# GpSimd computes a three-variance reciprocal square root; pipeline steps written out

## The diff under test

GpSimd raises `var` to the power -0.5 in one operation per step (`ALU.pow`, 128x6); VectorE only signals `ms_ready`, does its fillers, and waits for `root_ready`. The fillers hold at most five sort operations. GpSimd's window DMAs are dealt out: from step 15 on it first does the step's root and then issues seven windows. The hardware loop is gone on all engines, so that all 39 steps are written out and every wait is on a constant.

```diff
-        def piped(eng, step, loop_from=LOOP_FROM):
-            for i in range(FIRST, loop_from):
-                step(i, i % 2)
-            with eng.Fori(loop_from // 2, LOOP_TO // 2) as j:
-                step(2 * j, 0)
-                step(2 * j + 1, 1)
-            for i in range(LOOP_TO, END):
+        STEP_WINDOWS = 7
+        def piped(step):
+            for i in range(FIRST, END):
                 step(i, i % 2)
...
+            pool.memset(nhalf[:, :], -0.5).then_inc(s["zero_done"], 1)
...
-            pool.wait_ge(s["lists_stored"], 16)
-            pool.wait_ge(s["windows_ready"], 1)
-            for p in range(P):
-                pool.indirect_dma_start(...).then_inc(s["windows_in"], 16)
+            fetched = 0
+            for i in range(FIRST + 1, END):
+                if on(i, -1) or on(i, 2) or on(i, 4):
+                    pool.wait_ge(s["ms_ready"], i + 3)
+                    some(pool, s["rb_in_psum"], i - 2)
+                    nc.gpsimd.tensor_tensor(root[:, :], var[:, :], nhalf[:, :], ALU.pow).then_inc(s["root_ready"], 1)
+                if i <= COUNT_STEPS:
+                    continue
+                if fetched == 0:
+                    pool.wait_ge(s["lists_stored"], 16)
+                    pool.wait_ge(s["windows_ready"], 1)
+                for p in range(fetched, min(P, fetched + STEP_WINDOWS)):
+                    pool.indirect_dma_start(...).then_inc(s["windows_in"], 16)
+                fetched = min(P, fetched + STEP_WINDOWS)
...
-                fillers += [sort_found] * min(NEWTON_LINKS - len(fillers), max(0, sort_to - sort_n[0]))
+                fillers += [sort_found] * min(5, max(0, sort_to - sort_n[0]))
                 if on(i, -1) or on(i, 2) or on(i, 4):
-                    link("ms_ready", i + 3, last)
-                    if peeled:
-                        some(dve, s["rb_in_psum"], i - 2)
-                    rsqrt("newton", var[:, :], root[:, :], nhalf[:, :], newt[:, :], i + 1, fillers).then_inc(s["root_ready"], 1)
-                    dve.wait_ge(s["root_ready"], i + 2)
+                    last.then_inc(s["ms_ready"], 1)
                 else:
                     V.tensor_copy(newt[:, 0:1], var[:, 0:1]).then_inc(s["ms_ready"], 1)
-                    for filler in fillers:
-                        filler()
+                for filler in fillers:
+                    filler()
+                if on(i, -1) or on(i, 2) or on(i, 4):
+                    dve.wait_ge(s["root_ready"], i + 2)
```

More of the change, by code:

```diff
@@ L346, in build @@
         IDX_AFTER = ((1, 3, 0), (3, 4, 1), (4, 6, 2), (6, GROUPS // 2, None))
-        FIRST, LOOP_FROM, LOOP_TO, END = -2, 6, GRAPHS - 2, GRAPHS + 5
+        FIRST, END = -2, GRAPHS + 5
         COUNTED_BEFORE, COUNT_STEPS = 16, 14
@@ L446, in step @@
                     sp.dma_start(tab_t[bass.ds(i - 5, 1), :, :, :][0], tb[:, q, :, :]).then_inc(tb_stored[q], 16)
-            piped(sp, step)
+            piped(step)
             for p in range(2):
@@ L544, in _ @@
             alone(pool)
-            pool.wait_ge(s["lists_stored"], 16)
-            pool.wait_ge(s["windows_ready"], 1)
-            for p in range(P):
-                pool.indirect_dma_start(bk.bitcast(i32)[:, p * WINDOW:(p + 1) * WINDOW], None, lists,
-                                        bass.IndirectOffsetOnAxis(ap=window_at[:, p:p + 1], axis=0),
-                                        bounds_check=last_window, oob_is_err=False).then_inc(s["windows_in"], 16)
+            pool.wait_ge(s["zero_done"], 4)
+            fetched = 0
[10 more added lines that the diff above has]
+                for p in range(fetched, min(P, fetched + STEP_WINDOWS)):
+                    pool.indirect_dma_start(bk.bitcast(i32)[:, p * WINDOW:(p + 1) * WINDOW], None, lists,
+                                            bass.IndirectOffsetOnAxis(ap=window_at[:, p:p + 1], axis=0),
+                                            bounds_check=last_window, oob_is_err=False).then_inc(s["windows_in"], 16)
+                fetched = min(P, fetched + STEP_WINDOWS)
+            assert fetched == P
             last_source = pool.to_reg(M - 1)
@@ L680, in _ @@
             pe.wait_ge(s["iotas"], 6)
-            piped(pe, step, COUNT_STEPS + 2)
+            piped(step)
             obank = [bank_T[:, :], bank_A[:, :]]
@@ L896, in step @@
                     nc.scalar.activation(window_at[:, :], windows_bank, ACT.Identity, scale=0.5).then_inc(s["windows_ready"], 1)
-            piped(act, step, COUNT_STEPS + 2)
+            piped(step)
             obank = [bank_T[:, :], bank_A[:, :]]
@@ L1298, in step @@
                     mean_var("ln2", i - 2, tiles(i - 3), st2, mv2[:, q, :, :])
-            piped(dve, step, COUNT_STEPS + 2)
+            piped(step)
             def slink(ins):
```

## What the kernel has to compute

```python
def _layernorm(x, eps=1e-5):
    return (x - mean(x)) / sqrt(var(x) + eps)

xn  = _layernorm(x)                         # root 0: var of x
agg = eps * xn + adj @ xn
h   = agg @ W1 + b1                         # 128 -> 512
h   = silu(h * rsqrt(mean(h**2) + 1e-6) * rms_weight)   # root 1: mean square of h
x   = x + h @ W2 + b2                       # 512 -> 128
xn2 = _layernorm(x)                         # root 2: var of the new x
# router on xn2: attention over 524288 edges grouped by destination, softmax,
# per-node scores, top 2 of 4 experts; out = sum of gated gelu(xn2 @ We1) @ We2
out = x + ffn(xn2)
```

## Baseline

| | |
|---|---|
| time, median of 3 runs | 1101.46 us (1101.27 to 1101.98) |
| profiled execution, span from first to last instruction | 1099.2 us |
| busy, share of the span: PE, PEld (weight loads) | 72%, 60% |
| busy: DVE, ACT, POOL | 81%, 42%, 53% |
| mean granted TensorE clock | 0.803 |

### Its profile

The page is one execution under the profiler, slowest core; times in us unless marked ns, Lnnn a source line. Parts: engine busy times, 40 slices in busy tenths (PEclk is TensorE's granted clock), DMA queues, the critical chain, the costliest instruction groups (busy, mean ns, idle before and its releaser), DMA issues. The chain is left out here.

```text
span 1099.2 us, 17145 instructions
## 1 busy us (share of the span) xinstructions
PE 789.6 (72%) x4928; PEld 658.6 (60%) x4928; DVE 885.9 (81%) x2992; ACT 464.1 (42%) x1163; POOL 579.7 (53%) x529
## 2 busy tenths in 40 slices
PE   0002899999999988969999999999996203334323
PEld 0001788888888976857888888888885202121123
DVE  7999799977888877999699950488887788988388
ACT  1006899984555544534555555100001212525223
POOL 2000000007777761067777777888888777787400
PEclk9999788889999987988999999755555555665656
DMA  8000111112223112121222220000000112335401
GB/s 251 14 0 15 39 32 47 47 39 52 50 50 65 32 10 28 57 67 48 72 81 67 86 67 9 8 7 7 7 6 9 36 20 56 105 95 152 111 19 39
DMA packets 72785, 55.03 MB, mean 50 GB/s; under 512 B 32534, under 2 KB 65433, under 8 KB 72732
## 3 DMA queue, kind: packets, MB, share of 16 engines
q1 hardware_dynamic: 56204, 48.72, 13.8%
q0 software_dynamic: 16384, 5.54, 5.7%
q10 hardware_dynamic: 144, 0.20, 0.0%
HBM read 36.65 MB, written 17.76 MB: 49 GB/s over the span
## 5 line engine op out<-in xcount | busy, mean ns | idle before, releaser
L564 POOL DMA_INDIRECT sb_arena<-table,sb_arena x384 | 444.6, 1158 | 169.3 <-issue 116.7
L548 POOL DMA_INDIRECT sb_late<-lists,sb_window_at x128 | 128.1, 1001 | 281.7 <-DMA lists<-sb_arena 240.0
L728 PE MATMUL ps_four<-sb_late 128*128 128x64 bf16 x1064 | 136.8, 301 | 4.3 <-DVE sb_late L1374 1.3
L1372 DVE TENSOR_TENSOR sb_late<-sb_far_lo,sb_iota_lo 128x1792 bf16<-128x1792 bf16 x76 | 83.0, 1093 | 68.9 <-PE ps_four L728 65.9
L728 PEld LDWEIGHTS ps_four<-sb_late 128*128 128x128 bf16 x1064 | 122.5, 143 | 18.5 <-DVE sb_late L1374 16.1
L701 PE MATMUL ps_four<-sb_we,sb_arena 128*128 128x128 f32 x1024 | 132.0, 282 | 0.0
L701 PEld LDWEIGHTS ps_four<-sb_we,sb_arena 128*128 128x128 f32 x1024 | 119.8, 192 | 14.7 <-issue 14.7
L693 PE MATMUL ps_H<-sb_x2nT,sb_we 128*128 (+1 forms) x512 | 124.6, 388 | 0.0
L919 ACT ACTIVATE sb_arena<-ps_H,sb_be_c 128x256 f32<-128x256 f32 x256 | 107.2, 471 | 30.4 <-PE ps_H L693 28.5
L693 PEld LDWEIGHTS ps_H<-sb_x2nT,sb_we 128*128 128x128 f32 x512 | 95.1, 196 | 11.0
L844 ACT ACTIVATE sb_arena<-sb_arena,sb_owner_mid 128x368 f32<-128x368 f32 x128 | 77.0, 602 | 52.7 <-DVE sb_arena L1112 49.8
(11 more groups left out here) (263 smaller groups left out, 1432.1 us busy)
## 6 DMA issues: line engine op xcount, KB each, us to landing
outputs<-sb_arena SPq DMA_DIRECT2D x24, 512.0 KB, 2.7
sb_arena<-outputs SPq DMA_DIRECT2D x12, 1024.0 KB, 6.8
sb_arena<-in_adj SPq DMA_DIRECT2D x32, 256.0 KB
sb_arena<-table,sb_arena POOLq DMA_INDIRECT x384, 2.8
sb_x2nT<-in_L_ffn_edge_index SPq DMA_DIRECT2D x8, 512.0 KB, 7.6
sb_xs<-in_x SPq DMA_DIRECT2D x32, 128.0 KB, 2.3
out_x<-sb_xs SPq DMA_DIRECT2D x12, 256.0 KB, 2.6
sb_late<-lists,sb_window_at POOLq DMA_INDIRECT x128
```

Source lines behind the costliest of these rows:

```text
L548: pool.indirect_dma_start(bk.bitcast(i32)[:, p * WINDOW:(p + 1) * WINDOW], None, lists, bass.IndirectOffsetOnAxis(ap=window_at[:, p:p + 1] ...
L564: pool.indirect_dma_start(rows[:, g, c, o, :], None, table[0:M, :], bass.IndirectOffsetOnAxis(ap=idxT[:, at:at + 1], axis=0), bounds_check ...
L728: last = nc.tensor.matmul(ps_F, hot_lo[k][:, :, c], hot_hi[k][:, :, c], start=(first and c == 0), stop=(end and c == FB - 1))
L1372: V.tensor_tensor(hot_lo[k], far_lo[:, bass.ds(b * FB, FB)].unsqueeze(1).to_broadcast([P, P, FB]), iota_lo[:, :, :], ALU.is_equal)
```

## Timing with the edit

Run time went up by 3.5%.

The changed kernel takes 1140.81 us (median of 4 runs, 1133.71 to 1142.29) against 1101.72 us before: a ratio of 1.035, 95% interval 1.0323 to 1.0377. It is 39 us slower. The profiled execution took 1140.6 us, with a span of 1138.9 us.

A forecast was written before the change was run, and what follows sets the result against it. The prediction took GpSimd, issuing windows and roots in order, to become the limit of steps 16 to 33: 1101.5 - 3 + 9.1 + 10.8 = 1118.4 us. It predicted 1118 us, 8 times in 10 within 1101 to 1138.

The forecast's parts named there:

- Twelve operations leave VectorE, but their latency is hardly on the path that sets a step: Steady steps: TensorE takes the root up without a recorded wait, so a faster root returns little.
- The steps in which ScalarE counts: Steps with ScalarE busy for 119.60 of 130 us: gain bounded by 10 us, taken as 3 us.
- the sum: Whole kernel: 1101.5 - 3 + 9.1 + 10.8 = 1118.4 us.
- The root of step 33 comes behind 126 windows: GpSimd's order: this root could start no sooner than 415.28 us, against 406.21 before, 9.1 us late.
- Each root keeps GpSimd for an estimated 0.6 us: Steps 16 to 33: each root stops GpSimd issuing, 0.6 us with hand-over, 18 x 0.6 = 10.8 us.
- The delay of the pipeline reaches the end nearly whole: After the pipeline: sorting the windows, 384 gathers and experts wait for its end, so nearly all the delay remains.
- Writing out the steps gives little, as the loop's turns hide behind GpSimd: Pipeline loop: writing out its steps gives little; no size was given.
- The range of 1101 to 1138 us: Whole kernel: the measured time falls within it 8 times in 10; 1138 us goes with 1.5 us per root.
- The strongest way to a faster kernel: Rival: VectorE was the real limit, windows delay only roots with slack; about 1091 us; faster by over 0.2%: 0.12.

## Looking back

### Why the prediction had the direction right and the size wrong

**The main cause.** GpSimd works in order, and the change put the pipeline's roots into the same queue as 128 indirect DMAs that keep it busy for 1.30 us each. A step of seven windows and a root takes 10.44 us there, where a step otherwise takes 8.07 us; the roots wait for windows, and the other engines wait for the roots, VectorE and TensorE directly and ScalarE for TensorE's matmuls on them. With all windows moved behind the last root the last variances came at 408.1 us, with the windows between the roots at 453.3 us. These 45.2 us are the interleaving. Against it stand 6.3 us, by which the written-out steps alone brought the last variances forward, and 2.3 us from the relieved VectorE, which leaves the measured 36.7 us. Six windows a step in place of seven gave 9.15 us a step and 1127.0 us in all.

**Twelve operations leave VectorE, but their latency is hardly on the path that sets a step**: right. With GpSimd free for the roots, steady steps took 8.07 us, as they did with the twelve operations on VectorE. From 260 to 400 us VectorE then waited 23.3 us for TensorE's matmuls with W2 and 12.9 us for roots, and the step was no shorter. TensorE meets the root behind its own matmuls with W2; with all windows behind the last root it is ready 2.15 us before TensorE reads it.

**The steps in which ScalarE counts may give up to 10 us; the sum took 3**: too much. Their length stayed at 10.2 us and the first window moved by 0.4 us. ScalarE was busy for 119.47 of 130 us after, 119.60 before, and VectorE's relief (114.14 to 100.21 us) turned into idle time. The stretch from 110 to 240 us after the change (busy us and instructions of PE, PEld, DVE, ACT, POOL, then granted clock, DMA share, GB/s):

```profile
110.00:240.00 130.00, 124.79 (x713) 106.89 (x714) 100.21 (x366) 119.47 (x350) 17.19 (x13) 0.82 0.15 41
```

**The root of step 33 comes behind 126 windows and is 9.1 us late from these alone**: right as arithmetic. Before, the 127th window started at 415.28 us and TensorE took that root up at 406.21. After, GpSimd did work in this order, seven windows and a root in turn.

**Each root keeps GpSimd for an estimated 0.6 us, twice the 0.3 us idle gap ahead of a window, 10.8 us for eighteen**: the step that failed. An idle gap between DMAs says nothing about what a power costs. The power took 1.34 us for 128x6 elements and 1.37 us of the queue (10.49 us from root to root between 280.39 and 290.88, less 9.12 us of windows), so that eighteen roots cost 24.7 us and not 10.8. The power itself is the price and not the place: a multiplication on the same tile took 0.20 us and brought the kernel to 1110.5 us. The Trainium skill, page "GPSIMD Engine Reference", section 4.1 Engine selection, puts elementwise operations with two inputs on GpSimd at about half of VectorE's speed. Here the multiplication took 0.20 us on GpSimd against 0.17 us for an operation with two inputs of the same 128x6 size on VectorE, 1.2 times and not two, and the power took some eight times as long. The measurement decides.

**What the sum left out.** GpSimd stood idle for 2.8 us ahead of step 16's root, since its windows were done before the variances were there. Tallied for the moment at which TensorE takes up the root of step 33: 9.1 + 24.7 + 2.8 - 0.4 = 36.2 us, measured 442.00 - 406.21 = 35.8 us. The same terms account for the time: 1140.8 us were measured where the sum gave 1118.4, and of these 22.4 us the price of the power is 13.9, the gain in the counting steps that did not come 2.6, the idle time ahead of step 16 2.8, and the part behind the pipeline 3.0.

**The delay of the pipeline reaches the end nearly whole**: right; 36.7 us at the last variances, 39.7 us at the end of the span. The remaining 3 us lie in the part behind. There the 384 gathers took 564.7 us from first to last start against 560.3 us. Nothing in the change touches them, one of the four runs took 1133.71 us, and the other kernels show 560.1 to 561.3 us; what it is stays open.

**Writing out the steps gives little, as the loop's turns hide behind GpSimd**: right in the changed kernel, where GpSimd's 10.44 us a step stand over it. But the loop's turns were not small in themselves: with its steps written out and nothing else changed, the kernel was 5.4 us faster (0.9954, interval 0.9933 to 0.9974).

**The range of 1101 to 1138 us** had 1.5 us per root as its upper end, above the true 1.37. Its 1138 comes out only without the 3 us of gain (1101.5 + 9.1 + 27 = 1137.6; with the gain it is 1134.6). What it lacked was the 2.8 us of idle time ahead of step 16 and the 3 us behind the pipeline. The strongest way to a faster kernel, a VectorE that had been the real limit (1091 us), did not happen: steady steps were 8.07 us with and without its twelve operations.

### What to carry to other kernels

Before work moves to an idle engine, add up what that engine already does in one period of the pipeline, in its own order: here 9.1 us of DMA issue in a step of 8.07 us left no room for anything, although GpSimd was idle for 47% of the span. An engine that only issues DMAs has a queue like any other, and a short operation that others wait for does not belong behind a batch of long ones. Price an operation by a row of that operation; where none exists, its price is the range's width.

### What the runs showed of the hardware that was not expected

- A power of 128x6 fp32 elements on GpSimd takes 1.34 us, a multiplication on the same tiles 0.20 us: nearly seven times.
- An indirect DMA keeps GpSimd for 1.00 us and 0.30 us follow before the next; the window right behind a power comes after 0.18 us but takes 1.07 to 1.14 us (the first of all 1.23).
- The hardware loop of two steps cost 0.4 us a step on average, unevenly: 7.9, 8.5, 7.9 and 10.2 us, the last at a granted clock of 0.86 to 0.89 with TensorE recorded as busy throughout, against an even 8.07 us at 1.00 with the steps written out. Why the clock falls in these steps was not tested.
- In the changed kernel TensorE waits for the root in most steps (14 waits are recorded from 240 to 450 us), and its granted clock over 280 to 430 us is 0.84, where before it was 0.96 over 260 to 400 us (1.00 is 2.4 GHz); its W1 matmuls in a step (eight of 128x256) took up to 3.76 us, where most steps before had 1.97. The distance of two roots (10.44 us) is accounted for by GpSimd's own work, so that this did not set the step.
